# A nine-phase graph network on one core: one-hots laid out in pairs, and layer 1's sums by source in four arrays instead of eight

## The diff under test

The one-hot tiles hold tiles 2v and 2v+1 interleaved element by element, so that the comparison's innermost dimension is two adjacent 16-bit elements in all three operands; TensorE reads each tile at a stride of two. In phase 0 the one-hots are made in pieces of two tiles between the steps of the chain. The sums by source go to four arrays, array u % 4, each with a semaphore of its own; every add waits for the one before it on its array. They are zeroed in phase 3. In the groups, three VectorE instructions over 1024 elements are split into eight of 128 or four of 256. In the node stage four parts are loaded into two buffers, the sums of the next chunk stand ahead of the current chunk's updates, and the bias terms are added to x earlier, while the nodes are projected.

```diff
+K1 = 4
-        by_src = [nc.dram_tensor("by_src%d" % u, (NPAD, H), F32).ap() for u in range(U1)]
+        by_src = [nc.dram_tensor("by_src%d" % u, (NPAD, H), F32).ap() for u in range(K1)]
...
-        iota_h = sb("iota_h", [P, P], BF16)
+        iota_pair = sb("iota_pair", [P, P, 2], BF16)
...
-        hot_lo = big[:, 5 * T:5 * T + HOT].bitcast(BF16).rearrange("p (h u c) -> p h u c", h=2, u=U)
+        hot_lo = big[:, 5 * T:5 * T + HOT].bitcast(BF16).rearrange("p (h v c w) -> p h v c w", h=2, v=U // 2, w=2)
...
-            with sp.Fori(0, NC) as c:
-                for a in by_src_v:
-                    sp.dma_start(a[:, bass.ds(c * (C * H), C * H)], zeros[:, 0:C * H]).then_inc(zeroed, 16)
...
+                        if k == 3 and q % 2:
+                            sp.dma_start(by_src_v[q // 2][:, bass.ds(i * (C * H), C * H)], zeros[:, 0:C * H]).then_inc(zeroed, 16)
...
-                    if begun:
-                        pool.wait_ge(added, m * (16 * U1))
-                        pool.sem_inc(added_free, 1)
                     for u in range(U1):
+                        if begun or u >= K1:
+                            pool.wait_ge(added[u % K1], m * (16 * U1 // K1) + u // K1 * 16)
+                            pool.sem_inc(pool_go, 1)
+                        if begun and u == K1:
+                            pool.sem_inc(added_free, 1)
                         pool.indirect_dma_start(
-                            out=by_src[u], out_offset=bass.IndirectOffsetOnAxis(ap=add_idx[:, h, u:u + 1], axis=0),
+                            out=by_src[u % K1], out_offset=bass.IndirectOffsetOnAxis(ap=add_idx[:, h, u:u + 1], axis=0),
...
-                        ).then_inc(added, 16)
+                        ).then_inc(added[u % K1], 16)
...
-                    ins = pe.matmul(counts, hot_lo[:, h, u], hot_hi[:, h, u], start=False, stop=False, skip_group_check=True)
+                    ins = pe.matmul(counts, hot_lo[:, h, u // 2, :, u % 2], hot_hi[:, h, u // 2, :, u % 2], start=False, stop=False, skip_group_check=True)
...
-                            for half in range(2):
-                                part = part_sums[:, (half * C + c) * H:(half * C + c + 1) * H]
-                                pe.matmul(ps_main[:, c // 4, at], part, ident[:], start=half == 0, stop=half == 1)
+                            pe.transpose(ps_main[:, c // 4, at], part_sums[:, h, 0, c * H:(c + 1) * H], ident[:])
...
+            def hot(target, key, at, width):
+                shape = [P, target.shape[1], width, 2]
+                return tt(target, iota_pair[:, 0:width].unsqueeze(1).to_broadcast(shape),
+                          key[:, at].rearrange("p (v w) -> p v w", w=2).unsqueeze(2).to_broadcast(shape), ALU.is_equal)
...
+                            if k == 0:
+                                pair, at = slice(u // 2, u // 2 + 1), bass.ds(n * U + u // 2 * 2, 2)
+                                if u % 2 == 0:
+                                    hot(hot_lo[:, s % 2, pair], src_lo, at, P)
+                                else:
+                                    ins = hot(hot_hi[:, s % 2, pair], src_hi, at, J)
...
-                        if k == 0:
-                            v.wait_ge(count_used, n + 1)
-                            v.sem_inc(v_go, 1)
-                            hot(hot_lo[:, s % 2], src_lo, bass.ds(n * U, U), U, P)
-                            hot(hot_hi[:, s % 2], src_hi, bass.ds(n * U, U), U, J).then_inc(count_ready, 1)
...
+                    chunk = x_cur[:, bass.ds(c * (C * F), C * F)]
+                    v.wait_ge(x_ready, c + 1)
+                    settled()
+                    step.up(tt(split(agg[:, 0]), spread(W["eb2"][0][:, 0:F]), per_node(deg_src, c * C), ALU.mult))
+                    step.up(tt(split(agg[:, 1]), spread(W["eb2"][0][:, F:2 * F]), per_node(deg_dst, c * C), ALU.mult))
+                    settled()
+                    step.up(tt(chunk, chunk, agg[:, 0], ALU.add))
+                    settled()
+                    step.up(tt(chunk, chunk, agg[:, 1], ALU.add))
...
-                        step.up(tt(same[:, h], by_tile(src_b[:, h]), src_c[:, h].unsqueeze(2).to_broadcast([P, U1, P]), ALU.is_equal))
+                        step.up(nc.vector.tensor_copy(src_key, src_c[:, h]))
+                        settled()
+                        for u in range(U1):
+                            ins = nc.vector.scalar_tensor_tensor(same[:, h, u], src_b[:, h, u * P:(u + 1) * P], src_key[:, u:u + 1],
+                                                                 ones[:], ALU.is_equal, ALU.mult)
+                        step.up(ins)
...
-                        step.up(tt(rows_s[:, h], rows_s[:, h], rows_t[:, h], ALU.add))
+                        for u in range(0, W1G, 2 * H):
+                            ins = tt(rows_s[:, h, u:u + 2 * H], rows_s[:, h, u:u + 2 * H], rows_t[:, h, u:u + 2 * H], ALU.add)
+                        step.up(ins)
...
-                        tt(arg, rows_s[:, h], t_emb, ALU.add).then_inc(arg_ready, 1)
+                        for u in range(0, W1G, 2 * H):
+                            ins = tt(arg[:, u:u + 2 * H], rows_s[:, h, u:u + 2 * H], t_emb[:, u:u + 2 * H], ALU.add)
+                        ins.then_inc(arg_ready, 1)
...
+                sum_parts(0, 0, 0, begun=False)
+                with v.Fori(0, CTURNS - 1) as i:
+                    step.enter(i, 2 * (1 + CENTER_STEPS))
+                    sum_parts(i * 2 + 1, 1, i)
+                    add_updates(i * 2, 0)
+                    sum_parts(i * 2 + 2, 0, i + 1)
+                    add_updates(i * 2 + 1, 1)
```

More of the change, by code:

```diff
@@ L47 @@
 BN_EPS = 1e-5
+assert U % 2 == 0
 assert BN_PARTS * BN_LEN == N and BN_LEN <= 512
 assert NC * C == J and NC % 2 == 0 and G % S == 0 and S % 2 == 0 and G1 % 2 == 0 and G1 * U1 == T and PAD_NODE >= N
+assert U1 % K1 == 0 and G == NC * 2 * S and K1 == S
 assert ZW * G * len(ZERO_PHASES) == T * H and ZW <= C * H
@@ L162, in gnn_program @@
         time_c = sb("time_c", [P, 2, U1])
+        src_key = sb("src_key", [P, U1])
         earlier = sb("earlier", [P, 2, U1])
@@ L177, in gnn_program @@
         HOT = U * P
-        hot_lo = big[:, 5 * T:5 * T + HOT].bitcast(BF16).rearrange("p (h u c) -> p h u c", h=2, u=U)
-        hot_hi = big[:, 5 * T + HOT:5 * T + HOT + U * J].bitcast(BF16).rearrange("p (h u c) -> p h u c", h=2, u=U)
+        hot_lo = big[:, 5 * T:5 * T + HOT].bitcast(BF16).rearrange("p (h v c w) -> p h v c w", h=2, v=U // 2, w=2)
+        hot_hi = big[:, 5 * T + HOT:5 * T + HOT + U * J].bitcast(BF16).rearrange("p (h v c w) -> p h v c w", h=2, v=U // 2, w=2)
         W1G = U1 * H
@@ L193, in gnn_program @@
         scratch = own[:, 2 * W1G + 2 * W1G:2 * W1G + 3 * W1G]
[L194 to L198, removed]
+        both_parts = big[:, 0:2 * K1 * C * H].rearrange("p (h k c) -> p h k c", h=2, k=K1)
+        part_sums = rows_flat[:, 0:4 * C * H].rearrange("p (h k c) -> p h k c", h=2, k=2)
+        agg1 = big[:, 2 * K1 * C * H:(2 * K1 + 2) * C * H].rearrange("p (h c) -> p h c", h=2)
+        dT = big[:, (2 * K1 + 2) * C * H:(2 * K1 + 3) * C * H]
         new_s = big[:, 2 * W1G:2 * W1G + 2 * C * H].rearrange("p (h c) -> p h c", h=2)
@@ L279, in gnn_program @@
         stored1 = [sem("stored1_0"), sem("stored1_1")]
-        added, added_free = sem("added"), sem("added_free")
+        added, added_free = [sem("added%d" % u) for u in range(K1)], sem("added_free")
         carry1_turned, carry1_in, carry1_added = sem("carry1_turned"), sem("carry1_in"), sem("carry1_added")
-        nidx1_ready, parts_in, parts_free = sem("nidx1_ready"), sem("parts_in"), sem("parts_free")
+        nidx1_ready, parts_in, parts_free = sem("nidx1_ready"), [sem("parts_in0"), sem("parts_in1")], sem("parts_free")
         agg1_in = [sem("agg1_in0"), sem("agg1_in1")]
@@ L285, in gnn_program @@
         parts_summed = sem("parts_summed")
-        tmp_sum = sem("tmp_sum")
         block = ctx.enter_context(nc.Block())
@@ L394, in layer1 @@
                     sp.wait_ge(stored1[h], TURNS1 * 16 + 16)
-                sp.wait_ge(added, 16 * U1 * G1)
-                with sp.Fori(0, NC) as c:
[L398 to L404, removed]
-                for a in by_src_v:
-                    sp.dma_start(a[:, bass.ds(c * (C * H), C * H)], zeros[:, 0:C * H]).then_inc(zeroed, 16)
+                for u in range(K1):
+                    sp.wait_ge(added[u], 16 * U1 // K1 * G1)
+                with sp.Fori(0, CTURNS) as i:
+                    for h in range(2):
+                        c = i * 2 + h
+                        sp.wait_ge(parts_free, c + 1)
+                        for u in range(K1):
+                            sp.dma_start(both_parts[:, h, u, :], by_src_v[u][:, bass.ds(c * (C * H), C * H)]).then_inc(parts_in[h], 16)
             for k in range(PHASES):
@@ L411, in _ @@
                 store_table(k)
[L412 to L416, removed]
+                each = 2 * S
+                with sp.Fori(0, G // each) as i:
```

(89 more changed lines are left out.)

## The computation

```python
# degrees: how many edges have each node as target, and as source
# network 0: four convolutions       x = relu(segment_sum(x[src] * dinv[src] * dinv[dst], dst) @ W + b)
# network 1 ("layer 1"), for each edge:
t_emb = silu(t[:, None] * Wt + bt)
h = silu(concat([x[row], x[col]]) @ W1 + t_emb + b1)          # 128 wide
out = h @ W2 + b2
update = concat([out[:, :64], out[:, 64:]])                   # to the source, and to the target
result = segment_sum(update, concat([row, col]))
# network 2: two convolutions; network 3: three layers of gather, weight, segment_sum, two products
x = layernorm(x + result)                                     # after each network
```

## The kernel as it stood

| what | value |
|---|---|
| median of the timed runs | 25731.87 us |
| the profiled execution: its own time, span | 25748.17 us, 25746.3 us |
| mean granted clock of TensorE | 0.689 |
| GpSimd, VectorE, TensorE, ScalarE busy | 73%, 35%, 8%, 4% |
| first count of degrees | until 422 us |
| phase 0's gathers | until about 2580 us |
| layer 1: nodes projected, groups, node stage | 9130, 9290 and 14490 to 14830 us |
| landing of an add by source at the end of the groups (chain of waits) | 3.28 to 3.41 us |
| node stage, from one chunk's first sum to the next (chain of waits) | 23.2 us |
| gap between two indirect issues of GpSimd | 0.30 us |

### Its profile

How to read it: one execution, slowest core, us unless ns; L and a number is a source line. 1 busy time by engine, 2 the same in 40 slices (tenths; PEclk the granted TensorE clock), 3 DMA queues, 4 the chain that set the end, 5 groups by cost and what they waited for, 6 DMA issues and landing times.

```text
span 25746.3 us, 137603 instructions
## 1 busy us (share of the span) xinstructions
PE 2067.1 (8%) x10124; PEld 1661.7 (6%) x10124; DVE 8895.5 (35%) x27437; ACT 930.6 (4%) x1379; POOL 18891.5 (73%) x18343
## 2 busy tenths in 40 slices
PE   2000100000100021111111200010010000001001
PEld 2000100000100021111111200010010000001001
DVE  7444222222222245555555422222233323332333
ACT  0000000000000011111111000000000000000000
POOL 2777777777777778888888567777767776776775
PEclk9999999999999975555555555555555555555555
DMA  3111222222222234444444412212212211221221
GB/s 112 48 48 48 67 77 79 70 77 79 66 53 52 51 94 100 100 99 100 100 98 100 134 52 52 52 49 52 52 47 53 52 48 50 52 53 45 53 52 42
DMA packets 1143022, 1743.22 MB, mean 68 GB/s; under 512 B 390041, under 2 KB 609059, under 8 KB 1142800
## 3 DMA queue, kind: packets, MB, share of 16 engines
q0 software_dynamic: 763520, 710.75, 16.2%
q1 hardware_dynamic: 379456, 1032.02, 11.0%
HBM read 868.05 MB, written 876.33 MB: 68 GB/s over the span
## 4 chain that ended last, share of the span: by engine, by line
POOL 67%; issue 26%; DVE 3%; PE 2%; DMA 1%; POOLq 1%; DVEq 0%; ACT 0%; SPq 0%; ACTq 0%
POOL rows L462 52%; POOL by_src L511 9%; POOL rows L497 4%; POOL agg L486 2%; DVE big L1061 1%; DMA agg<-partial,nidx 1%; PE ps_out L725 0%; PE ps_out L689 0%; PE ps_main L677 0%; PE ps_main L791 0%; DVE rows L1482 0%; PE ps_main L748 0%; DVE stats L1302 0%; PE ps_main L749 0%; DVE rows L1173 0%
## 5 line engine op out<-in xcount | busy, mean ns | idle before, releaser
L462 POOL DMA_INDIRECT rows<-table,idx x14112 | 13589.1, 963 | 5100.9 <-issue 5100.9
L1173 DVE SCALAR_TENSOR_TENSOR rows<-rows,mask_g 128x64 f32<-128x64 f32 x14112 | 4021.2, 285 | 9300.7 <-DMA rows<-table,idx 7311.0
L511 POOL DMA_INDIRECT by_src<-big,add_idx x1568 | 2554.7, 1629 | 489.7 <-issue 477.1
L497 POOL DMA_INDIRECT rows<-table_s,idx x1568 | 1667.8, 1064 | 478.0 <-issue 477.7
L1168 DVE TENSOR_TENSOR rows<-rows,edge_w 128x896 f32<-128x896 f32 x336 | 367.0, 1092 | 3361.2 <-DMA rows<-table,idx 3361.2
L654 PE MATMUL ps_last<-rows,chain 128*128 128x64 f32 x18 | 6.2, 447 | 16057.1 <-DVEq L1177 16057.1
L767 PE MATMUL ps_main<-big,own 128*128 128x128 f32 x3136 | 726.8, 426 | 4440.7 <-ACT big L909 4440.7
L486 POOL DMA_INDIRECT agg<-partial,nidx x882 | 866.2, 982 | 289.4 <-issue 246.4
L654 PEld LDWEIGHTS ps_last<-rows,chain 128*128 128x128 f32 x18 | 4.6, 314 | 16058.6 <-DVEq L1177 16058.6
L767 PEld LDWEIGHTS ps_main<-big,own 128*128 128x128 f32 x3136 | 679.0, 328 | 4488.6 <-issue 4488.6
L1061 DVE TENSOR_TENSOR big<-iota_h,big 128x1792 bf16<-128x1792 bf16 x448 | 779.1, 1799 | 14.4 <-PEq L628 0.5
(11 more groups left out here) (185 smaller groups left out, 4666.4 us busy)
## 6 DMA issues: line engine op xcount, KB each, us to landing
partial<-rows SPq DMA_DIRECT2D x1008, 448.0 KB, 2.5
rows<-table,idx POOLq DMA_INDIRECT x14112, 2.4
fill_t<-zeros SPq DMA_DIRECT2D x224, 448.0 KB, 3.3
big<-sorted_src_row SPq DMA_DIRECT2D x196, 512.0 KB, 4.7
big<-fill_t SPq DMA_DIRECT2D x196, 512.0 KB, 5.5
partial<-own SPq DMA_DIRECT2D x196, 512.0 KB, 2.8
by_src<-zeros SPq DMA_DIRECT2D x112, 448.0 KB, 4.6
big<-by_src SPq DMA_DIRECT2D x112, 448.0 KB, 6.2
```

The source lines that it names most:

```text
L462: pool.indirect_dma_start(out=rows[:, s, u * F:(u + 1) * F], out_offset=None, in_=table, in_offset=bass.IndirectOffsetOnAxis(ap=idx[:, s, ...
L497: pool.indirect_dma_start(out=rows_s[:, h, u * H:(u + 1) * H], out_offset=None, in_=table_s, in_offset=bass.IndirectOffsetOnAxis(ap=idx1[: ...
L511: pool.indirect_dma_start(out=by_src[u], out_offset=bass.IndirectOffsetOnAxis(ap=add_idx[:, h, u:u + 1], axis=0), in_=merged[:, h, u * H:( ...
L1173: step.up(nc.vector.scalar_tensor_tensor(rows[:, s, u * F:(u + 1) * F], before, mask_g[:, s, u:u + 1], rows[:, s, u * F:(u + 1) * F], ALU. ...
```

## Forecast, written ahead of the run

GpSimd's stream of indirect transfers was taken to bound the kernel nearly everywhere. The terms 165 + 125 + 190 + 140 - 20 = 600 us off gave 25130 us, range 24980 to 25310 us.

## Timing with the edit

The kernel now needs 1.6% less time.

The changed kernel takes 25316.31 us, the median of four runs (25308.58 to 25322.95), against 25732.25 us of the kernel before on the same chip: ratio 0.9839, 95% interval [0.9824, 0.9855]. It is 416 us faster; 600 were forecast, and the time lies just above the range, which ended at 25310 us.

A forecast was written before the change was run, and what follows sets the result against it.

The forecast's parts named there:

- layer 1's groups: Layer 1's groups: splitting three 1.2 us VectorE instructions shortens GpSimd's adds and gathers, about 0.12 us x 1568 = 190 us off.
- the waits on each array are met: Layer 1's groups: four issues take 7.4 us, a landing 3.4, so the new waits per array expose no landing.
- The strongest way to be slower: Layer 1's groups: GpSimd does not run ahead over the new waits, 3.4 us exposed per group, 670 us; slower 0.04.
- First count: Start of the kernel: paired 16-bit elements let VectorE make one-hots at two elements per cycle, 165 us off.
- Phase 0: Phase 0's gathers: one-hots cut into pieces nearly stop holding GpSimd, 0.08 x 1568 = 125 us off.
- Node stage: Layer 1's node stage: four arrays halve the sums and the next chunk overlaps, 13 us a chunk instead of 23, 140 us off.
- 20 lost in the stage ahead: Stage ahead of the node stage: the bias work moved into it costs 20 us back.

## Afterwards

### Why the prediction missed: one moved release took back the largest term

The change made the kernel faster by 416 us, from 25732 to 25316 us; 25130 us had been forecast, with a range up to 25310. The runs named below stand beside 25769 us for the kernel before, so the main ones are given with their ratio to that.

**Main cause of the gain.** The one-hots laid out in interleaved 16-bit pairs take about half the time, as the groups of instructions before and after show (mean ns behind the bar):

```profile
L1061 DVE TENSOR_TENSOR big<-iota_h,big 128x1792 bf16<-128x1792 bf16 x224 | 452.5, 2020 | 14.4 <-PEq L628 0.5 <-issue 0.2
L1067 DVE TENSOR_TENSOR big<-iota_pair,big 128x1792 bf16<-128x1792 bf16 x112 | 121.2, 1082 | 0.5 <-PEq L634 0.5
```

This is what the Trainium skill has in "VectorE: DVE Perf Modes", section "The perf-mode tier table": a `tensor_tensor` of 16-bit operands in SBUF can run at twice the rate of one of 32-bit operands, and the trace agrees once all three operands have adjacent elements.

With the paired one-hots alone the kernel took 25393 us, ratio 0.9855. In the changed kernel the first gather starts 184 us earlier, and phase 0's gathers take 153 us less because GpSimd's transfers are held less. The node stage of layer 1 gave another 171 us.

**The step that failed: layer 1's groups, forecast 190 us shorter, measured 97 us longer.** The reasoning was that splitting three VectorE instructions of 1.2 us shortens GpSimd's transfers, and that the waits on each array are met because four issues take longer than one landing. Both held: adds fell from 1629 to 1584 ns and gathers from 1064 to 990, together (2554.7 + 1667.8) - (2483.3 + 1551.8) = 187 us, and no add stood waiting for its array's landing beyond the usual 0.3 us gap. What failed is that the shorter transfers were taken as time saved, with the waiting between them unchanged. What was not read is the one line that moved with the waits: the release (`added_free`), by which GpSimd tells VectorE that the merged rows may be overwritten, from the head of a group's adds to behind the fifth add's wait. Before, it came 9.5 us ahead of the next group's first add; now it comes 4.8 us after the first add (median), of which 4.5 are that add's landing, where 3.4 had been reckoned. VectorE waits for it in order ahead of the next group's work, and ScalarE's copy behind that, so release, VectorE, ScalarE and the first add's landing form a loop of about 27.0 us, longer than GpSimd's own 25.4 us. GpSimd stood idle for 335 us on ScalarE's copy (7 us before). With the release alone put back to the head, and all waits on the arrays kept, the kernel took 25060 us, ratio 0.9727, 709 us less than the kernel before, and the groups 4997 us, 197 less than before: the forecast term, to 7 us. With the release two adds later it took 25840 us, ratio 1.0029, 72 us slower than the kernel before.

The strongest way to be slower that the prediction named, a landing exposed once in each group for 670 us, was near it: the landing of the first add does stand in each group's loop, but by way of the release and not of a wait of GpSimd's own, and only the 1.6 us by which the loop exceeds GpSimd's own 25.4 us show.

**The splits alone are not a gain.** They add some 1.9 us to VectorE's share of the loop. With the release late and the three long instructions back, the kernel took 25348 us, the same ratio of 0.9839: the wait for ScalarE's copy fell to 16 us, and slower transfers (gathers 1126 ns, adds 1625) took its place.

**First count, forecast 165 us, measured 184.** Right in mechanism; the fixed part of each instruction was taken too large: the forecast allows (380 - 165) / 222 = 0.97 us an instruction, and 0.89 was measured.

**Phase 0, forecast 125 us, measured 153.** Right in sign, wrong in the reason: it was said that cutting the one-hots into pieces frees GpSimd. With them paired but in one piece phase 0 took 2011 us against 2143 before and 1989 with pieces: 132 us come from the halved duration, 22 from the cut. So the term came out near in part by luck.

**Node stage, forecast 140 us and 20 lost in the stage ahead, measured 171 and 2.** A chunk was expected to take 13 us; it takes about 11, and the bias work lengthens the stage ahead by only 2 us, in which VectorE is busy for 54 of 130 us. With each chunk's sums back behind the updates of the chunk before, the stage took 300 us, so 99 us are the sums done one chunk ahead. The other 71 were not taken apart.

**Left over: 31 us in the phases that the change hardly touches** (phases 1 to 3, and 4 to 8). The gather's median is 944 ns in some of the profiled executions and 947 in others, which is some 3 ns x 12500 = 38 us. It goes with no part of the change: executions of one and the same kernel lie as far apart (25022 to 25066 us with the release put back, 25390 to 25427 us with the one-hots alone). The cause stays open.

### What to carry to other kernels

When a diff moves a wait, list every signal that stood behind the old one and ask, for each, who waits for it in order and what that engine does afterwards; the transfer that was waited for may be free while the release behind the wait is not. An engine that is far from full can still bind through such a loop (VectorE is busy for 58% of the groups here, 35% of the kernel): add up the loop's pieces from one group of the timeline and compare them with the busy engine's own period. Before splitting instructions to free another engine, check that the time they add is not in that loop.

### What the runs showed of the hardware that was not expected

- What a VectorE instruction with two SBUF inputs costs GpSimd's indirect transfers depends on its length and on the transfer under it. A pair of 1.23 us made two gathers 1.0 and 0.2 us longer, and one add 0.47 us longer; a pair of 2.02 and 1.58 us made two gathers 1.06 and 0.26 us longer, a pair of 1.08 and 0.86 us one gather 0.15 us longer. The Trainium skill ("SBUF — State Buffer", section "SBUF: two separate sides") has the shared ports as a lock that is held for the whole instruction; that transfers grow agrees, but here none grew by the full length of an instruction.
- GpSimd's waits ahead of indirect transfers are taken well before the transfers run: the release behind the wait for the first add's landing came while the third add was running, and 0.3 us stood before each issue with or without such waits.
- An add into DRAM lands later when loads run beside it. In the kernel before, a group's fifth and sixth adds, issued while the next group's loads are, land 6.0 and 5.4 us after their start (medians), and the first three and the last 3.3 to 3.4 us; in the changed kernel it is the first add, 4.5 us.
- Strided reads of the interleaved one-hots did not slow TensorE: 3136 products take 291.9 us against 291.6.
